# A five-layer recommendation network on one core: gram units and turns of chunk one at other steps, and layer 3's last rows tile by tile

### What is the reference?

```python
bottom_mlp_output = bottom_output[:, 0, :]                      # 2048 x 128
interaction = jnp.einsum('bnd,bmd->bnm', bottom_output, bottom_output)
interaction_flat = interaction[:, _TRIL_R, _TRIL_C]             # 351 pairs of 27
x = jnp.concatenate([bottom_mlp_output, interaction_flat, zero_pad], axis=1)
x = jax.nn.relu(x @ W0.T + b0)      # 480 -> 1024
x = jax.nn.relu(x @ W1.T + b1)      # -> 1024
x = jax.nn.relu(x @ W2.T + b2)      # -> 512
x = jax.nn.relu(x @ W3.T + b3)      # -> 256
return x @ W4.T + b4                # -> 1
```

### What does the change do?

In chunk one six of eight units and three of four turns get other steps: units 2 to 7 go from steps 43, 53, 64, 80, 95, 103 to 41, 57, 65, 78, 96, 104, and turns 0 to 2 from 45, 71, 94 to 46, 72, 90. In layer 3 of every chunk rows 0 and 1 are still worked row by row over both tiles, and rows 2 and 3 are then worked tile by tile: first both for tile 0, then both for tile 1.

```diff
-        UNIT_AT = [{21: 0, 31: 1, 43: 2, 53: 3, 64: 4, 80: 5, 95: 6, 103: 7}] + \
+        UNIT_AT = [{21: 0, 31: 1, 41: 2, 57: 3, 65: 4, 78: 5, 96: 6, 104: 7}] + \
             [{2: 0, 15: 1, 28: 2, 41: 3, 54: 4, 67: 5, 80: 6, 93: 7}] * (CHUNKS - 2) + [{}]
-        TURN_AT = [{45: 0, 71: 1, 94: 2, 112: 3}] + [{31: 0, 57: 1, 83: 2, 106: 3}] * (CHUNKS - 2) + [{}]
+        TURN_AT = [{46: 0, 72: 1, 90: 2, 112: 3}] + [{31: 0, 57: 1, 83: 2, 106: 3}] * (CHUNKS - 2) + [{}]
...
             def layer3(c):
-                for k in range(KT3):
-                    pe.wait_ge(split_done, nth(c, 2, k) + 1)
-                    for m in range(MT3):
-                        if k == 0 and m:
-                            pe.wait_ge(relu_done, nth(c, 2, m) + 1)
-                        cols = slice(k * SIZES[3] + m * P, k * SIZES[3] + (m + 1) * P)
-                        last = product(acc[:, m, :], w3h[:, cols], w3l[:, cols], h1h[:, H3 + k, :], h1l[:, H3 + k, :],
-                                       k == 0, k == KT3 - 1)
-                        if k == KT3 - 1:
-                            last.then_inc(tile_done, 1)
+                half = KT3 // 2
+                for k, m in [(k, m) for k in range(half) for m in range(MT3)] + \
+                        [(k, m) for m in range(MT3) for k in range(half, KT3)]:
+                    if m == 0:
+                        pe.wait_ge(split_done, nth(c, 2, k) + 1)
+                    if k == 0 and m:
+                        pe.wait_ge(relu_done, nth(c, 2, m) + 1)
+                    cols = slice(k * SIZES[3] + m * P, k * SIZES[3] + (m + 1) * P)
+                    last = product(acc[:, m, :], w3h[:, cols], w3l[:, cols], h1h[:, H3 + k, :], h1l[:, H3 + k, :],
+                                   k == 0, k == KT3 - 1)
+                    if k == KT3 - 1:
+                        last.then_inc(tile_done, 1)
```

### Where does the old version spend its time?

The page is one execution under the profiler, slowest core; times in us unless marked ns, Lnnn a source line. Parts: engine busy times, 40 slices in busy tenths (PEclk is TensorE's granted clock), DMA queues, the critical chain, the costliest instruction groups (busy, mean ns, idle before and its releaser), DMA issues.

```text
span 454.6 us, 12363 instructions
## 1 busy us (share of the span) xinstructions
PE 444.4 (98%) x5575; PEld 373.7 (82%) x5575; DVE 220.7 (49%) x415; ACT 138.7 (31%) x237; POOL 0.7 (0%) x6
## 2 busy tenths in 40 slices
PE   8999999899999999999999999999999999999996
PEld 7999987688788787888888788888888879899983
DVE  4877453535285452413325353323136788657234
ACT  3775322231243222111113222111113565332241
POOL 0000000000000000000000000000000000000000
PEclk9999999999999999999999999999999999999999
DMA  8967797745219424533572223822335120460100
GB/s 310 387 227 281 303 300 281 275 195 186 97 47 389 164 81 176 225 140 108 217 282 92 71 84 126 314 96 97 128 151 159 73 92 2 139 233 1 46 1 0
DMA packets 24102, 74.74 MB, mean 164 GB/s; under 512 B 2930, under 2 KB 9074, under 8 KB 20466
## 3 DMA queue, kind: packets, MB, share of 16 engines
q1 hardware_dynamic: 24050, 73.95, 45.1%
HBM read 65.55 MB, written 8.40 MB: 163 GB/s over the span
## 4 chain that ended last, share of the span: by engine, by line
PE 90%; DVE 4%; DMA 2%; issue 1%; SPq 1%; ACT 1%; DVEq 0%
PE work L1061 18%; PE work L1062 17%; PE work L1063 17%; PE acc L1061 8%; PE acc L1062 8%; PE acc L1063 8%; PE gps L1070 7%; DMA xmid<-x_t 2%; PE acc L1088 1%; PE gps L1063 1%; PE gps L1062 1%; PE gps L1061 1%; SPq L377 1%; PE gps L1111 1%; DVE turned L757 1%
## 5 line engine op out<-in xcount | busy, mean ns | idle before, releaser
L1061 PE MATMUL work<-h1h,w1s 128*128 128x512 f32 (+1 forms) x208 | 81.9, 394 | 0.0
L1062 PE MATMUL work<-h1h,w1s 128*128 128x512 f32 (+1 forms) x208 | 79.6, 383 | 0.0
L1063 PE MATMUL work<-h1l,w1s 128*128 128x512 f32 (+1 forms) x208 | 79.6, 383 | 0.0
L558 ACT ACTIVATE act_out<-work,bias 128x512 f32<-128x512 f32 (+1 forms) x56 | 36.8, 657 | 113.1 <-PE work L1063 113.1
L1061 PE MATMUL work<-featH,w0l 126*128 126x512 f32 (+5 forms) x160 | 57.1, 357 | 0.0
L1062 PE MATMUL work<-featH,w0h 126*128 126x512 f32 (+5 forms) x160 | 56.0, 350 | 0.0
L1063 PE MATMUL work<-featL,w0h 126*128 126x512 f32 (+5 forms) x160 | 55.4, 346 | 0.0
L1061 PE MATMUL acc<-h2h,w2l 128*128 128x512 f32 x128 | 50.8, 397 | 0.0
L1062 PE MATMUL acc<-h2h,w2h 128*128 128x512 f32 x128 | 50.0, 390 | 0.0
L1063 PE MATMUL acc<-h2l,w2h 128*128 128x512 f32 x128 | 49.9, 390 | 0.0
L757 DVE STREAM_TRANSPOSE turned<-grams 128x864 f32<-128x864 f32 x16 | 31.1, 1944 | 34.5 <-ACT grams L514 34.5
(11 more groups left out here) (126 smaller groups left out, 593.8 us busy)
## 6 DMA issues: line engine op xcount, KB each, us to landing
xraw<-x_t SPq DMA_DIRECT2D x48, 432.0 KB, 5.8
w1s<-w_parts SPq DMA_DIRECT2D x20, 1024.0 KB, 4.9
stage<-w_t SPq DMA_DIRECT2D x16, 512.0 KB, 5.9
w_parts<-w1s SPq DMA_DIRECT2D x8, 1024.0 KB, 6.6
xfirst<-x_t SPq DMA_DIRECT2D x9, 432.0 KB, 6.4
xmid<-x_t SPq DMA_DIRECT2D x5, 432.0 KB, 10.8
w0raw<-w_t SPq DMA_DIRECT2D x4, 512.0 KB, 10.6
w2raw<-w_t SPq DMA_DIRECT2D x4, 512.0 KB, 10.3
```

The source lines that it names most:

```text
L558: act.activation(act_out[:, slot(layer, m, more), cols], bank[:, cols], ACT.Relu, bias=bias[:, row:row + 1]).then_inc(relu_done, 1)
L1061: pe.matmul(dst, wl, ah, start=start, stop=False)
L1062: pe.matmul(dst, wh, ah, start=False, stop=False)
L1063: return pe.matmul(dst, wh, al, start=False, stop=stop)
```

### What were the times without the change?

| what | value |
|---|---|
| time, median of 3 runs | 456.82 us |
| time of the profiled execution | 456.43 us |
| its span | 454.6 us |
| TensorE busy (PE) | 444.4 us, 98% |
| VectorE busy (DVE) | 220.7 us, 49% |
| ScalarE busy (ACT) | 138.7 us, 31% |
| granted TensorE clock, mean | 1.0 |
| start to start of three matmuls of 512 columns | 0.68 us |
| one unit of grams, undisturbed | 1.2 us |
| instruction queue (q8), whole span | 44 packets, 0.72 MB |
| longest wait of TensorE put down to issue | 1.6 us, once |

### What happened to the run time?

Faster: a run takes 0.51% less time than it did.

The changed kernel takes 454.67 us (median of 10 runs, 454.09 to 455.09) against 456.83 us (median of 10 runs, 455.71 to 458.67) for the kernel before on the same chip: 2.16 us less, ratio 0.9949, 95% interval 0.9934 to 0.9963. The granted clock in the profiled execution is 0.999 of full speed, 1.000 before.

What follows compares the result with a forecast made beforehand. TensorE, busy 98% of the span, was taken to bound the kernel. Gains of 1.56 + 0.56 + 0.4 = 2.5 us took 456.8 to 454.3 us; the stated prediction was 454.4 us, range 453.4 to 456.0.

Steps and rivals of the forecast that it cites:

- The late instruction block: Chunk one, unit 3: its 1.56 us stop is a late block; four steps later the block has landed; gain 1.56 us.
- the DMA engines full: Before unit 3's stop in chunk one: the 16 DMA engines had been over 95% busy for 6 us.
- Turn 2 away from unit 6: Chunk one, steps 90 and 96 instead of 94 and 95: unit 6 no longer waits for the turn's subtraction; gain 0.56 us.
- Layer 3's last rows tile by tile: Kernel's end: tile 0 ready one product earlier, so the second cast starts about 0.4 us earlier; gain 0.4 us.
- the last row's split is in time: Kernel's end, layer 3: last row wanted about 446.0, its split ends at 445.69, so no new wait.
- the other chunks gain nothing: Chunks other than the last: layer 3's new order gives nothing.
- the sum: Whole kernel: three gains, 1.56 + 0.56 + 0.4 = 2.5 us, giving 454.3 us.
- a late block in another unit: Moved units meet late blocks elsewhere: one new stall alone would leave 455.9 us; slower had chance 0.06.
- The price for two more stops: Strongest way to slower: old stall kept and two more like it, 456.8 - 1.0 + 3.1, given as 459.0 us.

### Why was the prediction right, and what it missed?

Main cause: in chunk one TensorE stopped for 1.56 us in the middle of gram unit 3, because the next block of its instructions had not arrived, and the change removes that stop. The 1.56 us are idle time; from start to start unit 3 went from 2.94 to 1.20 us. Of the 2.16 us by which the kernel became faster (456.83 to 454.67 us), this is by far the largest part. Moving only unit 3 (step 53 to 57) took the kernel from 456.02 to 454.9 us; moving only unit 2 (43 to 41) took it to 454.61 us; either one alone takes the whole stop out of the trace.

The prediction was 454.4 us, between 453.4 and 456.0; 454.67 us were measured. It added up three gains, 1.56, 0.56 and 0.4 us, to 2.5 us.

- The late instruction block, 1.56 us forecast. Right that a block was late, and near in size (1.74 us from start to start; in another execution with the same tables the idle time was 1.01 and not 1.56 us). The reason was half of the story. The prediction let the later unit 3 do it; that is enough by itself, as the run with unit 3 alone showed, with the block's packet still late (it started at 79.86 us, against 80.46 before). But unit 2's earlier step is enough too: it makes the loads and the store behind unit 2 go out 1.3 to 1.6 us earlier, and the packet starts at 78.04 us. With the units left in place and only the store and the load of W1 sent 4.2 us earlier, unit 3 lost 0.27 us (and a product ahead of it 0.24 us) instead of 1.0 to 1.6 us, and the kernel went from 456.08 to 454.7 us. So the transfers bear on when the block comes, and the unit's step sets when it is needed. The prediction saw the DMA engines full (it says over 95% for 6 us; by single microseconds they were at 88% to 106%) but gave the transfers no part in its reckoning. The changed kernel has both cures, and one would have done.
- Turn 2 away from unit 6, 0.56 us forecast. Right: with only the turn moved to step 90 the wait vanished from the rows, and no wait of that size came up between 60 and 135 us. From start to start it was 0.64 us.
- Layer 3's last rows tile by tile, about 0.4 us at the end. Right: with only this order changed the stretch from the last layer 3 to the answer went from 8.51 to 8.15 us. The forecast that the last row's split is in time also held (it ends at 443.77 us, and its product starts at 444.16 us), and so did the one that the other chunks gain nothing: between turn 3 of chunk one and the first matmul of the last layer 3 the two kernels run in step (1.92 us apart at both places).
- The step that failed is the sum, 2.5 us: it had no term for what unit 3's new step does to VectorE. VectorE transposes unit 3's grams and picks the pairs ahead of the split of W2's second quarter, before as after; with the unit later the split came later (it ended at 88.51 instead of 87.73 us), and layer 2 waited for it: 0.27 us in the changed kernel (0.43 us from start to start), 0.35 us with unit 3 moved alone, nothing with unit 2 moved alone. With 0.27 us taken off and 0.37 for 0.4, the sum is 2.22 us. From start to start it is 1.74 + 0.64 + 0.37 - 0.43 = 2.32 us. The gains were taken too small and the loss was left out, and the two slips partly cancel: that the forecast came within 0.3 us is in part luck.
- The risk that was priced, a late block in another unit, did not come up in the profiled execution. (The price for two more stops, 456.8 - 1.0 + 3.1, adds up to 458.9 and not 459.0 us.)

What the medians alone can't carry: the terms of unit 6 (0.56 us) and of the end (0.37 us) lie near or under the spread of the runs and are taken from the rows of single executions.

### What carries over to other kernels?

A stop of TensorE with no releaser but issue, inside a run of very short matmuls, is worth a look at the instruction queue's packets and at what the other queue moves just then. It can be cured from either side: need the block later, or get the burst out of its way; and check first which of the two the change already does. When a step of one engine's order is moved for its sake, read what waits for it in the orders of the other engines, and what stands behind that: here the split of W2 stood behind work that waited for unit 3, and ended 0.8 us later, while layer 2, no longer held up by the stop, wanted it 1.9 us earlier than before (88.2 against 90.1 us).

### What did the runs show of the hardware?

The instruction queue moves single packets of about 16 KB (0.72 MB in 44). Between a packet's start and TensorE's going on there were 2.2 to 2.7 us in all five stops that the runs showed. From the entry of a block to the start of the next packet there were 1.2 us after the stop of the kernel before (82.96 to 84.15 us), 1.5 us in the run with the store and the load of W1 sent earlier (78.18 to 79.68), but about 3 us (77.4, inferred, to 80.46) while the other queue kept the 16 DMA engines full. The share alone doesn't tell the delay: with only unit 2 moved the engines were as full (103% by the view from 77.1 to 78.0 us), and the packet started 0.9 us after the inferred entry (77.1 to 78.04 us). Why it got through there stays open.

The Trainium skill, page "Runtime: NRT & Kernel Launch", section "Instruction fetch mechanics", says that instructions come in blocks of 16 KiB, 256 instructions each, and that the next is fetched while the current one runs. The trace agrees with the size by its 44 packets (0.72 MB), and with the count by the two stops of the run with the store and the load of W1 sent earlier (78.18 and 82.38 us): 127 matmuls and as many weight loads, 254 instructions, lie between them. The same section says: "The cost of crossing a 16 KiB boundary is one DMA tail-bump, mostly hidden." For long matmuls that is what the rows show (unit 3's is the only wait among the longest of the kernel before that is put down to issue); for a unit that uses up a block's worth of instructions in 1.2 us, 1.56 us of it were not hidden.
